# Graph network of four layers: leaky function on ScalarE out of PSUM, mask added in the maximum, stacked scores and mixes by four heads

### What does this kernel compute?

```python
h = relu(layernorm(x))                       # ahead of each layer; x = x + layer(h)
# layer 0 (one head, slope 0.2) and layer 1 (four heads, then one output head, slope 0.01)
e = f_src[:, :, None] + f_dst[:, None, :]
e = where(e > 0, e, slope * e)
e = where(adj > 0, e, -inf)
out = softmax(e) @ Wh
# layer 1: elu, feed-forward and layernorm follow; layer 2: degree-weighted sum over neighbours
# layer 3: 8 heads of 32 features
scores = where(adj == 0, -inf, (q @ k.T) / sqrt(32))
out = (softmax(scores) @ v) @ Wo.T + bo
```

### Which lines change?

In graph attention the edge step of VectorE goes: ScalarE applies Prelu with bias straight out of PSUM, and VectorE adds the mask in the instruction that takes the extreme. The buffers of logits and extremes now alternate from round to round. In layer 3, transfers stack the parts of q (high, high, low) and k (high, low, high) of a pair of heads on 96 partitions, so one product replaces three. Rounds are ordered so that two successive ones hold four different heads, and one mix step serves both. The scheduler's durations, arrival times and priorities are replaced.

```diff
-               def edge(s, g):
-                   dve.wait_ge(dst_up[s], g + 1)
...
-                       ins = dve.scalar_tensor_tensor(LG[s][:, t, :], dst_bank(s, g)[:, 0:N], SD[s][:, t, h:h + 1],
-                                                      mask[:, t, :], ALU.add, ALU.add)
                def leak(s, g):
-                   act.wait_ge(edge_up[s], g + 1)
-                   act.activation(LK[s][:, :, :], LG[s][:, :, :], ACT.Relu, scale=1.0 / SLOPE[g] - 1.0).then_inc(leak_up[s], 1)
+                   act.wait_ge(dst_up[s], g + 1)
+                   h = g - 1 if 1 <= g <= H1 else 0
+                   for t in range(T):
+                       ins = act.activation(LGS[g % 2][s][:, t, :], dst_bank(s, g)[:, 0:N], ACT.Prelu,
+                                            bias=SD[s][:, t, h:h + 1], alpha=SLOPE[g])
+                   ins.then_inc(leak_up[s], 1)
                def logit(s, g):
-                       ins = dve.tensor_tensor_reduce(out=LG[s][:, t, :], in0=LG[s][:, t, :], in1=LK[s][:, t, :],
-                                                      scale=-SLOPE[g], scalar=3.0e38, op0=ALU.add, op1=ALU.min,
-                                                      accum_out=NMX[s][:, t:t + 1])
+                       ins = dve.tensor_tensor_reduce(out=LGS[g % 2][s][:, t, :], in0=LGS[g % 2][s][:, t, :],
+                                                      in1=mask[:, t, :], scale=-1.0, scalar=3.0e38, op0=ALU.add,
+                                                      op1=ALU.min, accum_out=NMX[g % 2][s][:, t:t + 1])
+def round_of(h):
+   return h // 4 * 2 + h % 2, h % 4 // 2
+def last_round(p):
+   return p // 2 * 4 + 2 + p % 2
+               def stack(s, p):
+                   sp.wait_ge(taken[s], T_KEY)
+                   sp.wait_ge(moved[s], M_Q)
+                   if p > 1:
+                       sp.wait_ge(score_up[s], last_round(p - 2) + 1)
+                   src = QK[s][p * DH:(p + 1) * DH, :, :].bitcast(f32).rearrange("p (a o) n -> p a (o n)", o=PAIR)
+                   dst = ER[s][:, 4 * (p % 2):4 * (p % 2) + 4, :].bitcast(f32).rearrange("p (a o) n -> p a (o n)", o=PAIR)
+                   for b, cols in enumerate((slice(0, 3, 2), slice(0, 4, 3), slice(1, 3))):
+                       sp.dma_start(dst[b * DH:(b + 1) * DH, :, :], src[:, cols, :]).then_inc(stacked[p % 2][s], 16)
                def score(s, h):
-                   if h == 0:
-                       pe.wait_ge(taken[s], T_KEY)
-                   else:
+                   pair, t = round_of(h)
+                   pe.wait_ge(stacked[pair % 2][s], 48 * (pair // 2 + 1))
+                   if h:
                        pe.wait_ge(smax_up[s], h)
...
                    for o in range(PAIR):
-                       for n, (a, b) in enumerate(((QH, KH), (QH, KL), (QL, KH))):
-                           last = pe.matmul(bankB[s][:, o * N:(o + 1) * N], a[s][r:r + DH, o, t * P:(t + 1) * P],
-                                            b[s][r:r + DH, o, :], start=(n == 0), stop=(n == 2))
+                       last = pe.matmul(bankB[s][:, o * N:(o + 1) * N], SQ[s][pair % 2][0:3 * DH, o, t * P:(t + 1) * P],
+                                        SK[s][pair % 2][0:3 * DH, o, :], start=True, stop=True)
-               def smix(s, h):
+               def smix(s, m):
+                   pe.wait_ge(pvals_up[s], GATS + 2 * m + 2)
...
                    for j in range(T):
-                       for o in range(PAIR):
-                           d = (pair * PAIR + o) * DH
-                           r, c = d % P, d // P * N + t * P
-                           last = pe.matmul(bankA[s][r:r + DH, c:c + P], VV[s][:, j, d:d + DH], PT[s][:, j, o * P:(o + 1) * P],
-                                            start=(j == 0), stop=(j == T - 1), tile_position=(0, r))
+                       for h in (2 * m, 2 * m + 1):
+                           pair, t = round_of(h)
+                           for o in range(PAIR):
+                               d = (pair * PAIR + o) * DH
+                               r, c = d % P, d // P * N + t * P
+                               last = pe.matmul(bankA[s][r:r + DH, c:c + P], VV[s][:, j, d:d + DH],
+                                                PTS[h % 2][s][:, j, o * P:(o + 1) * P], start=(j == 0), stop=(j == T - 1),
+                                                tile_position=(0, r))
+       HH, PTB = at_one_address("HH", "PTB", [K, N])
-       VV = [v[:, 2 * K:3 * K, :] for v in ET]
+       VV = X
+       PTS = [PT, PTB]
-FAVOUR = (0, 558512, -116344, -1212)
+FAVOUR = (919991, 3687790, 940745, 2249716)
```

More of the change, by code:

```diff
@@ L43 @@
 ROUNDS = GATS + H3
+PAIRS = H3 // PAIR
 SCALE = float(DH) ** -0.5
@@ L47 @@
 TURN = {LN0: 0, LN1: 1, LN2: 2, LN3: 3}
-STEPS = {"stats": ("D", 982), "coef": ("G", 1277), "norm": ("A", 986), "turn": ("P", 434), "hi": ("A", 478),
[2 rows of a table removed]
+STEPS = {"stats": ("D", 982), "coef": ("G", 1597), "norm": ("A", 986), "turn": ("P", 434), "hi": ("A", 478),
[2 rows of a table added]
          "pturn": ("P", 434), "pvals": ("A", 478), "rinv": ("D", 81), "mix": ("P", 1725), "x0": ("D", 884),
@@ L57 @@
          "up": ("P", 1725), "relu": ("A", 716), "gb": ("G", 2748, 1374), "down": ("P", 1725), "ysum": ("D", 694),
[5 rows of a table removed]
[5 rows of a table added]
          "wo": ("P", 1725), "done": ("D", 602)}
-LONG_STEPS = {("rinv", GATS): (666,), ("proj", 5): (5220,), ("vals", 0): (528,), ("vals", 5): (528,), ("rinv", 0): (314,),
-              ("expo", H1): (716,), ("elu", H1): (1548,), ("coef", LN2): (2651, 1277), ("coef", LN3): (2651, 1277)}
+LONG_STEPS = {("rinv", GATS): (666,), ("proj", 5): (5790,), ("vals", 0): (528,), ("vals", 5): (528,), ("rinv", 0): (314,),
+              ("expo", H1): (716,), ("elu", H1): (1548,), ("coef", LN2): (2971, 1597), ("coef", LN3): (2971, 1597)}
 HOP = {"PA": 220, "PD": 289, "PG": 224, "AD": 152, "AP": 262, "AG": 170, "DP": 256, "DA": 135, "DG": 155,
-       "GA": 75, "GD": 167}
+       "GA": 75, "GD": 167, "DS": 250, "PS": 250, "SP": 250}
 SETUP = -1
@@ L85 @@
 STEPS.update({name: (e, SET_TIMES[name]) for e in SET_STEPS for name, _ in SET_STEPS[e]})
[L87 to L92, removed]
-FAVOUR = (0, 558512, -116344, -1212)
[L96 to L110, removed]
+ARRIVE = {"adjf": 4300, "split0": 12020, "dots0": 12020, "bob": 15200, "split1": 27100, "dots1": 29500, "split5": 34500,
+          "dots5": 34500, "bias": 40400}
@@ new lines @@
+ARRIVE_TURN = (4300, 15200, 15900, 16600, 17700, 20000, 20000, 21400)
+ARRIVE_X = (3320, 12800, 14800, 24200)
+ISSUE = {"P": 2, "A": 0, "D": 0, "G": 0, "S": 0}
+FAVOUR = (919991, 3687790, 940745, 2249716)
+URGENT = {"pturn": 28851780, "turn": 21659781, "hi": 19338396, "score": 15111846, "eturn": 13512800, "mix": 12873148,
+          "klo": 11405940, "smax": 11171321, "down": 10656316, "done": 10086262, "oT": 9538883, "qs": 9435683,
+          "k": 9117943, "rinv": 8821345, "relu": 8329701, "sd": 8323776, "mhi": 8092219, "nbr": 7675331,
+          "norm": 6627020, "spturn": 6479910, "logit": 6439882, "vs": 5622797, "stats": 5593891, "lo": 5374285,
+          "expo": 4784227, "dst": 4534766, "v": 4073463, "eT": 3039086, "smix": 2788263, "gain": 1405279,
+          "qlo": 1163392, "oturn": 411888, "sdp": -406775, "elast": -540923, "ehi": -718875, "x1": -849637,
+          "stack": -1236216, "wo": -1907914, "spvals": -2586453, "pvals": -2729821, "prob": -2912342,
+          "msg": -2927638, "x2": -3531257, "onorm": -4318502, "x0": -4828217, "leak": -6308546, "ysum": -6817730,
+          "q": -7799567, "gb": -8106273, "coef": -9389738, "self": -9776093, "vals": -10352405, "elu": -11582094,
+          "proj": -12544773, "up": -13364760, "mlo": -14208915, "elo": -19364463, "ks": -21614310,
+          "sprob": -22453935, "pnorm": -25093543}
@@ new lines @@
+SET_FAVOUR = {"adjf": 18791998, "lo5": 17268528, "bob": 15740194, "bvo": 11938930, "split5": 11758770,
+              "bias": 8585742, "lo0": 8478088, "split0": 4680312, "dots0": 2409061, "cols5": 2365613,
+              "wturn": 1305284, "dots5": -487551, "lo1": -2804527, "split1": -3826479, "whi": -6309010,
+              "mask": -12266313, "wlo": -14631715, "dots1": -16094879}
+def round_of(h):
+    return h // 4 * 2 + h % 2, h % 4 // 2
+def last_round(p):
+    return p // 2 * 4 + 2 + p % 2
@@ L142, in soften @@
         add(("dst", g), ("dst", g - 1) if inner else None, ("pvals", g - 2) if inner and g > 2 else None, *before)
-        add(("edge", g), ("dst", g), ("prob", g - 1) if inner else None)
-        add(("leak", g), ("edge", g))
+        add(("leak", g), ("dst", g), ("prob", g - 2) if inner and g > 2 else None)
         add(("logit", g), ("leak", g))
@@ L152, in mix @@
         add(("pvals", g), ("pturn", g))
-        add(("mix", g), ("pvals", g), ("edge", g + 1) if 1 <= g < H1 else None)
+        add(("mix", g), ("pvals", g), ("leak", g + 1) if 1 <= g < H1 else None)
     def elu(e):
@@ L213, in pass_steps @@
     add(("vs", 0), ("v", 0))
```

(62 more changed lines are left out.)

8 lines of the change are left out of this document (removed), and 14 rows, old and new, of the table STEPS.

### What does the profiler show before the change?

The page is one execution under the profiler, slowest core; times in us unless marked ns, Lnnn a source line. Parts: engine busy times, 40 slices in busy tenths (PEclk is TensorE's granted clock), DMA queues, the critical chain, the costliest instruction groups (busy, mean ns, idle before and its releaser), DMA issues.

```text
span 281.8 us, 5321 instructions; the slowest of 8 cores (276.1 to 281.8 us)
## 1 busy us (share of the span) xinstructions
PE 246.4 (87%) x1729; PEld 212.4 (75%) x1729; DVE 200.8 (71%) x684; ACT 185.4 (66%) x484; POOL 86.7 (31%) x160
## 2 busy tenths in 40 slices
PE   1095888699999778999999997999989999999985
PEld 1084776488888567999889976998777998888763
DVE  1285699989999999998774587869677665445342
ACT  1264896454988878778734564466767767889850
POOL 3041149502024241222674456575333300000000
PEclk9999899889999999999999999999999999999999
DMA  5899830000000000000000000000000000010012
GB/s 134 184 247 337 177 79 0 1 3 0 0 0 3 0 0 3 1 0 2 0 0 2 1 0 2 1 0 2 1 3 0 2 0 2 2 40 2 0 40 74
DMA packets 8247, 9.52 MB, mean 34 GB/s; under 512 B 536, under 2 KB 7708, under 8 KB 8092
## 3 DMA queue, kind: packets, MB, share of 16 engines
q1 hardware_dynamic: 8220, 9.18, 12.2%
HBM read 8.13 MB, written 1.05 MB: 33 GB/s over the span
## 4 chain that ended last, share of the span: by engine, by line
PE 47%; DVE 19%; issue 8%; ACT 8%; DMA 4%; DVEq 4%; SPq 4%; POOL 4%; POOLq 1%; ACTq 0%
PE bankA L1145 8%; PE bankB L1332 7%; PE bankB L1145 7%; PE bankB L1230 6%; PE bankA L1350 4%; DMA X<-in_x 4%; DVE LG L944 4%; SPq L545 3%; DVE LG L935 3%; PE bankB L1370 3%; PE bankB L1243 2%; DVE EL L814 2%; PE bankA L1265 2%; ACT PR L727 2%; DVE PR L981 2%
## 5 line engine op out<-in xcount | busy, mean ns | idle before, releaser
L748 ACT ACTIVATE PT<-bankB 128x512 f32<-128x512 f32 x48 | 26.9, 596 | 12.8 <-PE bankB L1230 12.7
L646 POOL TENSOR_TENSOR QK<-EL,ER 128x256 fp32r<-128x256 f32 x24 | 19.6, 839 | 43.5 <-ACT ER L769 43.5
L1230 PE MATMUL bankB<-ident,PR 128*128 128x128 f32 x192 | 27.5, 278 | 3.9 <-ACT PR L727 1.9
L727 ACT ACTIVATE PR<-LG,NMX 128x256 f32<-128x256 f32 x48 | 23.9, 504 | 6.4 <-DVE NMX L944 6.4
L1230 PEld LDWEIGHTS bankB<-ident,PR 128*128 128x128 f32 x192 | 21.1, 141 | 7.8 <-ACT PR L727 2.4
L944 DVE CUSTOM_DVE_ANT_0 LG<-LG,LK 128x256 f32<-128x256 f32 x48 | 23.5, 532 | 1.0 <-ACT LK L719 0.8
L1332 PE MATMUL bankB<-QK 32*128 32x256 f32 x192 | 24.1, 293 | 0.1
L1332 PEld LDWEIGHTS bankB<-QK 32*128 32x128 f32 x192 | 20.1, 184 | 4.2 <-issue 3.5
L696 ACT ACTIVATE HN<-X,NMR,RS 128x256 f32<-128x256 f32 x32 | 17.5, 594 | 8.3 <-POOL NMR L615 8.1
L610 POOL TENSOR_TENSOR NM<-zero,MV 128x2 f32<-128x2 f32 x20 | 4.6, 231 | 56.4 <-DVE MV L904 56.4
L1083 DVE CUSTOM_DVE_ANT_0 LK<-bankB,mask 128x256 f32<-128x256 f32 x32 | 12.0, 422 | 10.7 <-PE bankB L1332 10.4
(11 more groups left out here) (225 smaller groups left out, 763.2 us busy)
## 6 DMA issues: line engine op xcount, KB each, us to landing
X<-in_x SPq DMA_DIRECT2D x4, 256.0 KB, 10.4
ET<-in_L_gnn_W_heads SPq DMA_DIRECT2D x4, 256.0 KB, 8.4
ET<-in_L_gnn_a_heads SPq DMA_DIRECT2D x1, 1024.0 KB, 12.9
ET<-in_L_gnn_W_out SPq DMA_DIRECT2D x1, 1024.0 KB, 13.4
out_dram<-ET SPq DMA_DIRECT2D x4, 256.0 KB, 2.2
VAL<-in_L_gnn_W SPq DMA_DIRECT2D x1, 512.0 KB, 9.6
LK<-in_adj SPq DMA_DIRECT2D x1, 256.0 KB, 2.9
VAL<-in_L_gnn_W SPq DMA_DIRECT2D x1, 256.0 KB, 4.2
```

The lines of the kernel that those rows point to most:

```text
L646: ins = pool.tensor_tensor(EQ[s][:, c * H1 + e, :], EL[s][:, c, :], ER[s][:, e * K + c, :].bitcast(f32), ALU.subtract)
L727: ins = act.activation(PR[s][:, t, :], LG[s][:, t, :], ACT.Exp, bias=NMX[s][:, t:t + 1], scale=-1.0, accum_out=SUM[g % 2][s][:, t:t + 1])
L748: act.activation(PT[s][:, :, :], two(bank), ACT.Copy).then_inc(pvals_up[s], 1)
L1230: last = pe.transpose(bank[:, j * N + t * P:j * N + (t + 1) * P], PR[s][:, t, j * P:(j + 1) * P], ident[:, :])
```

### What were the times without the change?

| what | value |
|---|---|
| time, median of 3 (range) | 284.63 us (284.43 to 285.93) |
| profiled execution, span of the slowest core | 281.8 us |
| spans of the 8 cores | 276.1 to 281.8 us |
| TensorE matmul busy | 246.4 us (87%), 1729 records |
| VectorE busy | 200.8 us (71%) |
| ScalarE busy | 185.4 us (66%) |
| GpSimd busy | 86.7 us (31%) |
| chain that ended last | TensorE 47%, VectorE 19%, issue 8%, ScalarE 8% |

### Did it help?

Run time went down by 6.5%.

The changed kernel takes 266.87 us (median of 4, 266.17 to 267.52) against 284.67 us before (284.43 to 285.93): a ratio of 0.9353, 95% interval 0.9306 to 0.9399. The profiled execution spans 265.6 us on its slowest core (261.0 to 265.6 us), against 281.8.

A forecast was written before the change was run, and what follows sets the result against it. The prediction took TensorE to set the pace from 60 us on: 284.6 - 16.1 (scores) - 7.5 (mixes) - 3 (attention idle) + 4 (ScalarE limit) + 1 (transfers) = 263, plus 1 for the order, so 264 us, range 257 to 273.

The forecast's parts named there:

- TensorE sets the pace from 60 us on: Whole kernel: after 60 us TensorE is the limit; the change takes its busy time from 246.4 to about 223 us.
- Scores down by 16.1 us: Layer 3 scores on TensorE: 192 matmuls, 24.1 us busy, become 64 of 96 rows, leaving about 8.0 us.
- Mixes down by 7.5 us: Layer 3 mixes on TensorE: 256 records stay, four heads side by side instead of two, so 15.0 us becomes 7.5.
- VectorE loses 26 us: Graph attention: VectorE drops 48 edge additions (13.7 + 7.0 us) and 0.11 us in each of 48 logits.
- Three us back in graph attention: Between 40 and 120 us VectorE is busiest and TensorE idles 8 us; 3 of these were expected back.
- ScalarE becomes the limit at the end, 4 us lost: Last 42 us: ScalarE, already busy for 29, becomes the limit as TensorE's work falls 11 us; 4 us off the gain.
- ScalarE's own bill: Graph attention leaks on ScalarE: 24 of 0.63 us become 48 of about 0.47, so 7.7 us more.
- Stacking transfers of 2 to 3 us, 1 us lost: Layer 3 stacking transfers: 2 to 3 us, costing about 1 us where only the last sample is left.
- The way to slower: ScalarE: Prelu and Exp share no table, two 1.28 us loads per round, 62 us, ending near 310; slower 0.05.
- The order: Whole kernel: 1 us added to the sum for an order of steps that must be found anew.
- The sum: Whole kernel: 284.6 - 16.1 - 7.5 - 3 + 4 + 1 = 263, plus 1 for the order, predicted 264 us.

### Why was the prediction right in its time and wrong in some of its terms?

The main cause of the gain is the work taken off TensorE in layer 3. With that part alone undone, in an order found anew, the kernel took 282.3 us against 268.7 us for the full change in an order found the same way: 13.6 us. TensorE was then busy for 252.1 us against 228.7. With the graph-attention part alone undone it took 274.9 us, so 6.3 us belong to that part. With both undone it took 289.4 us, and the two parts add up within 1 us (19.9 and 20.8). So about two thirds of the gain are layer 3's and one third attention's.

**TensorE sets the pace from 60 us on: right up to layer 3, and in most of it.** Its busy time fell by 19.8 us and the span by 16.2. With the score products issued three times over, its busy time rose by 13.0 us and the time by 9.5, so some of that work fell where TensorE was not the limit.

**Scores down by 16.1 us: the step failed in size.** The forecast divided the 24.1 us of 192 records by three. Measured, 64 records take 14.7 us, 9.4 us less. In a row a product of 96 rows costs 0.12 us, as forecast, and 64 of them would be 7.7 us. But the row is broken: the shortest record is 0.28 us long, and in the chain of waits a pair takes 0.24 us between other products and up to 0.48 where the row is broken. By the Trainium skill, page "TensorE: Matmul & The Clock Gate", section "Why this matters for your kernels", one matmul of 32 rows takes the time of one of 128; the traces agree, since products of 32 rows and of 96 cost about alike: six of 32 rows standing together took 0.90 us in the kernel before, and six of 96 rows took 0.71 to 0.95 us in the kernel that issues each score product three times.

**Mixes down by 7.5 us: the step failed in size.** The forecast halved the 15.0 us, as if every mix of two heads had stood alone. Their busy time fell to 9.9 us, 5.1 less, because in the kernel before some of them already ran side by side. Its chain of waits has both cases, and the same for the scores (start us, us, what; L1332 are scores, L1350 mixes):

```profile
212.15 1.25 PE bankB L1332 x12
213.40 0.59 PE bankA L1350 x16
...
236.86 0.90 PE bankB L1332 x6
237.76 0.56 PE bankA L1350 x8
```

A mix alone took 0.56 us, and two mixes of different samples, one behind the other, took 0.59 us together, seven times on the profiled core. Each time the kernel's indices put their heads into different column groups; the two pairs in the same groups took 1.00 and 1.12 us. So the new step of four heads saves about 0.55 us only where the two old ones had stood apart. Each mix issued twice over costs 0.42 to 0.44 us more of TensorE and 4.4 us of time in all. By the same page and section, products with 32 output columns each run side by side in column groups of their own. The trace agrees: 16 records of four groups pass in 0.57 us in the changed kernel, where 8 of two groups took 0.56 before.

**VectorE loses 26 us: it lost 13.7.** The 20.7 us of edge additions went, but the logits stayed at 24.2 us (23.5 before), where the forecast took 0.11 us off each, and the rest of VectorE's busy time grew by 6.3. The 0.53 us mean that it started from was no price of an instruction. The median is 0.42 us both before and after, the same as the layer 3 maximum out of PSUM; the mean is raised by a few records of up to 0.98 us, 10 of 48 above 0.7 us before and 12 after (see the last section).

**Three us back in graph attention: right in kind, too small.** The part is worth 5 to 7.5 us by the runs with it undone. The forecast also called VectorE the busiest engine from 40 to 120 us; between 60 and 80 it was not, as TensorE was busy for 20.00 of 20 us there. In the profile up to 180 us TensorE idles 27.6 us instead of 30.0 on the slowest core, and 23.8 instead of 27.9 by the median of the cores. A lower clock goes with it: with attention alone undone the slowest core had a granted clock of 0.966, against 0.987 with nothing undone.

**ScalarE becomes the limit at the end, 4 us lost: right in kind, about 6 in size.** From 180 us on TensorE idles 11.5 us, 6.1 more than before, while ScalarE is busy for 19.94 of 20 us between 220 and 240. That ScalarE is the limit is shown for that stretch, where its exps and moves make up 71% of the chain of waits; of the idle time 1.4 us lie in it, and for the 2.8 us between 180 and 200 and the 7.1 after 240 no run separates ScalarE's share from the other waits. ScalarE's own bill was small: its leaks rose by 5.4 us, its sum by 1.8.

**Stacking transfers of 2 to 3 us, 1 us lost: right in their time, too much for their cost.** The 48 transfers of 128 KB land in 2.4 us at the median, and TensorE waited 0.3 us for them, not 1:

```profile
ER<-QK SPq DMA_DIRECT2D x48, 128.0 KB, 2.4
```

**The way to slower, a table load at each change between Prelu and Exp: it didn't come.** The changed kernel has one table load of 1283 ns, as before. By the Trainium skill, page "ScalarE activation tables: per-element evaluation and per-set limits", section "What a function is on this engine", two functions of one set need no switch; that fits what the trace shows.

**The order: 1 us was set aside, and no edit moved the time more.** With the priorities and arrival times of the kernel before, the changed kernel took 301.5 us, 34.6 more. With one VectorE instruction and a drain added ahead of each of the 24 logits and the order kept, it took 283.3 us, 16.4 more, where the same kind of work costs 6 to 7 us in an order laid out for it.

**The sum: close, in part by luck.** The forecast's 264 us came out 3 us low while its terms were off by more. It took 9 us too much for scores and mixes together, but TensorE's busy time fell by 19.8 us of the 23.6 forecast, because about 5 us went that no term named. At most 3.6 of those 5 us are the clock's, an estimate from the granted clock over the first 60 us of the profiled core, 1.00 instead of 0.94. Three of the 32 layer 1 products of high weights and low activations took 628 ns each before, all between 54.6 and 58.0 us, where the granted clock was 0.50; the others, and all of them in the changed kernel, took 388 to 402. The rest isn't traced; the busy times of groups overlap, so their differences need not add up to the engine's. The other misses are 2 us too little for the loss at the end and 0.6 us too much for the idle time ahead of it on the profiled core, and against them stand the 2 us set aside for transfers and order, which this account doesn't show. In the profiled spans that leaves a gain of 16.2 us against 20.6 forecast; the timed runs gained 17.8.

What stays open: how much better an order than the changed kernel's exists for either program. The found orders were 0.9% and 1.6% behind the given ones, so the split between the two parts is known to about 2 us, not better. Nor was any run made that holds the clock apart from the waits, so how much of the attention part is clock isn't known.

### What carries over to other kernels?

When instructions on the pacing engine become fewer, price the survivors as they will stand, alone behind a wait with their latency bare, and not as the old group's busy time divided. Before halving a group by running its members side by side, look in the trace for those that already do. When a long static order is part of the kernel, the time put in or taken out on one engine in an unchanged order (16.4 us here) measures the misfit along with the work; undo the part and lay out the order anew, with a control that changes the order alone. And look at the median beside the mean of a group before taking a saving off it.

### What did the runs show of the hardware that was not expected?

The VectorE instruction of the logits, with two SBUF inputs of 256 columns, takes 0.42 us at the median, and 0.75 to 0.96 us in 12 of 48 records of the changed kernel, all of them while a GpSimd tensor operation was running. The timeline of the changed kernel (start us, us, engine, line) has both kinds within half a microsecond:

```profile
90.03 0.42 DVE L966 CUSTOM_DVE_ANT_0 LG<-LG,mask 128x256 f32<-128x256 f32 x1
90.10 1.81 POOL L672 TENSOR_TENSOR QK<-EL,ER 128x256 fp32r<-128x256 f32 x2 [0.92 <-ACT ER L801]
...
90.38 0.94 DVE L966 CUSTOM_DVE_ANT_0 LG<-LG,mask 128x256 f32<-128x256 f32 x1
```

The first had begun when GpSimd started, and kept its time; the second met it. The Trainium skill has this in "GPSIMD Engine Reference", section "Specifications": GpSimd shares its SBUF interfaces with VectorE, with contention for instructions of two SBUF inputs. The trace agrees. The removed edge additions read one input from PSUM; in the kernel before six of them started while such a GpSimd operation ran on the profiled core, and none took more than 0.48 us. So the logits' mean of 0.53 us before was the contention's and not that of the second input, and it did not fall when that input changed. No run here took GpSimd's work away, so how much time it costs the kernel wasn't tried.

A granted clock of 0.50, the lower of the two levels, 1.2 GHz, came after a stretch in which TensorE had little to do: with the priorities of the kernel before put back into the changed kernel it was busy for 2.3 of 5 us, then 2.0, then 0.2, and the 5 us after that were still at 0.50 though it was busy throughout. A hole in the order is paid for twice, once as waiting and once as slower work behind it: at a granted clock of 0.50 the kernel before took 628 ns for products that took 388 to 402 otherwise.
